# First part of a fused attention and feed-forward block: another order of normalisation, transposes and weight folds, and the last addition of the keys moved from TensorE and ScalarE to VectorE

**Profiler page.** One profiled execution on the slowest core, in us unless ns is written; L12 is line 12 of the kernel. 1 busy time (PEld: TensorE's weight loads), 2 busy tenths in 40 slices (PEclk: granted clock), 3 DMA queues, 4 the chain that ended last, 5 costly groups with the idle time before them and its releaser, 6 DMA issues.

```text
span 950.5 us, 22579 instructions; the slowest of 8 cores (947.2 to 950.5 us)
## 1 busy us (share of the span) xinstructions
PE 888.5 (93%) x8411; PEld 381.3 (40%) x8411; DVE 600.9 (63%) x785; ACT 495.5 (52%) x658; POOL 238.6 (25%) x294
## 2 busy tenths in 40 slices
PE   4999999999999999999999989999999999998894
PEld 2544444333333333333333334444444444443331
DVE  6644455978888889889888834335342533256756
ACT  2573334543333333332323257777777678867771
POOL 1121100244443434434434321112110411021003
PEclk8899999999999999999999999999999999999998
DMA  8997500002131221312213111020201623035544
GB/s 248 240 197 106 78 2 1 1 12 34 24 45 23 33 35 23 45 24 34 34 23 46 23 24 23 14 35 3 34 5 33 79 30 52 2 88 171 164 137 157
DMA packets 39593, 56.61 MB, mean 60 GB/s; under 512 B 3392, under 2 KB 23872, under 8 KB 39488
## 3 DMA queue, kind: packets, MB, share of 16 engines
q0 software_dynamic: 18336, 27.62, 20.3%
q1 hardware_dynamic: 21152, 27.55, 9.8%
HBM read 74.39 MB, written 8.39 MB: 87 GB/s over the span
## 4 chain that ended last, share of the span: by engine, by line
PE 72%; DVE 11%; issue 6%; ACT 4%; POOL 3%; DMA 2%; DVEq 0%; SPq 0%; ACTq 0%; POOLq 0%
PE PS L824 71%; DVE mp L1186 4%; DVE mp L1196 2%; DVE LY L1255 2%; DMA vS<-x 2%; POOL LY L791 1%; DVE Dc L1267 1%; ACT pT L1440 1%; POOL Dc L791 1%; ACT Dc L1423 1%; DVE hbuf L1299 1%; PE PS L886 1%; DVE hbuf L1310 1%; POOL hbuf L769 0%; ACT xnT L1440 0%
## 5 line engine op out<-in xcount | busy, mean ns | idle before, releaser
L824 PE MATMUL PS<-xnT,ring 128*128 128x512 bf16 x1536 | 358.4, 382 | 4.4 <-ACT pT L1473 2.2
L1186 DVE TENSOR_REDUCE mp<-PS 128x8 bf16<-128x1024 f32 x240 | 281.5, 1219 | 57.9 <-PE PS L824 57.0
L824 PEld LDWEIGHTS PS<-xnT,ring 128*128 128x128 bf16 x1536 | 140.4, 98 | 183.0 <-issue 34.4
L1440 ACT ACTIVATE pT<-PS 128x1024 bf16<-128x1024 f32 (+1 forms) x192 | 180.1, 992 | 35.9 <-PE PS L824 35.3
L824 PE MATMUL PS<-hbuf,ring 128*128 128x512 bf16 x768 | 187.1, 380 | 2.9 <-ACT pT L1476 1.1
L769 POOL TENSOR_TENSOR hbuf<-pT 128x512 bf16<-128x512 bf16 x84 | 96.3, 1147 | 191.2 <-ACT pT L1476 191.2
L1473 ACT ACTIVATE pT<-PS 128x512 bf16<-128x512 f32 x96 | 57.4, 598 | 124.5 <-PE PS L824 124.4
L1476 ACT ACTIVATE pT<-PS 128x512 bf16<-128x512 f32 x96 | 57.3, 597 | 124.5 <-PE PS L824 124.3
L824 PEld LDWEIGHTS PS<-hbuf,ring 128*128 128x128 bf16 x768 | 65.5, 97 | 89.1 <-issue 28.0
L824 PE MATMUL PS<-qT,kT 32*128 32x256 bf16 (+2 forms) x1280 | 86.3, 278 | 13.6 <-DVE hbuf L1299 6.4
L1267 DVE COPY Dc<-PS 128x512 f32<-128x512 f32 x32 | 22.1, 692 | 115.7 <-PE PS L824 115.2
(11 more groups left out here) (99 smaller groups left out, 794.0 us busy)
## 6 DMA issues: line engine op xcount, KB each, us to landing
hbuf<-xT SPq DMA_DIRECT2D x32, 256.0 KB, 6.0
out<-hbuf SPq DMA_DIRECT2D x32, 256.0 KB, 2.9
ring<-wg POOLq DMA_DIRECT2D x24, 256.0 KB, 3.9
ring<-wu POOLq DMA_DIRECT2D x24, 256.0 KB, 4.0
hbuf<-wqkv POOLq DMA_DIRECT2D x24, 256.0 KB, 9.9
ring<-wd POOLq DMA_DIRECT2D x24, 256.0 KB, 5.6
hbuf<-x SPq DMA_DIRECT2D x8, 512.0 KB, 9.3
vS<-x SPq DMA_DIRECT2D x8, 512.0 KB, 14.8
```

Of the source, the lines that this page charges most:

```text
L824: return pe.matmul(out, lhsT, rhs, start=start, stop=stop, skip_group_check=True)
L1186: ve.tensor_reduce(block_max[:, 2 * hp:2 * hp + 2, at:at + 4], pair(k).rearrange("p (h b k) -> p h b k", h=2, b=4), AX.X, ALU.max).then_in ...
L1440: sc.activation(probs(n)[:, hp * 1024:(hp + 1) * 1024].rearrange("p (h q) -> p h q", h=2)[:, :, 0:N], PS[:, b * 512:(b + 2) * 512].rearran ...
```

**Old kernel.**

| quantity | before |
|---|---|
| measured, median of 3 | 952.36 us |
| the profiled execution, its own time | 952.34 us |
| span of its slowest core (the eight: 947.2 to 950.5) | 950.5 us |
| TensorE busy, share of the span | 888.5 us, 93% |
| VectorE / ScalarE / GpSimd busy | 600.9 / 495.5 / 238.6 us |
| granted TensorE clock, 22 to 30 us | 0.50 |
| granted TensorE clock, 32 to 900 us | 1.00 |
| DMA engines' busy share, 5 to 70 us | 0.93 to 1.07 |
| TensorE busy, 160 to 300 us (VectorE) | 133.16 of 140 us (115.50) |
| first square roots of tiles 2 and 3 end | 16.41 us |
| scaled tiles 2 and 3 (VectorE, both) | 20.56 us, for 1.54 us |
| bias matmuls (12 in fp32, at clock 0.50) | 23.28 us, for 2.66 us |

**Computes.**

```python
xn = layernorm(x)                       # mean and variance over the 1024 channels
q, k, v = split(xn @ c_attn_w.T + c_attn_b)          # 16 heads of 64
q_lat = q @ q2l_w.T + q2l_b                          # 64 -> 32 for each head
k_lat = k @ kv2l_w.T + kv2l_b ; v_lat = v @ kv2l_w.T + kv2l_b
q_lat = q_lat * cos + rotate_half(q_lat) * sin
k_lat = k_lat * cos + rotate_half(k_lat) * sin
q_for_k = q_lat @ wqk_w.T + wqk_b
att = softmax(causal(q_for_k @ k_lat.T * L ** -0.5))
s = (att @ v_lat @ l2o_w.T + l2o_b) @ cproj_w.T + cproj_b
h = silu(xn @ wg.T) * (xn @ wu.T)                    # 3072 wide, int weights / 127
x = x + s * silu(h @ wd.T)
```

**Patch.** Six things change. Tiles 2 and 3 are scaled as soon as their square roots are there, ahead of the statistics of tile 4; later statistics, gate and up items are regrouped, with 9 and 4 filler matmuls ("WM") where there were 6 and 3. The second and third pairs of gate and up weights are issued when tiles 3 and 6 have landed, not tiles 4 and 7. From the fourth group of roots on, ScalarE carries out a small Sqrt ahead of the wait for the statistics and a small Silu behind the roots. Between tiles 12 to 15 each fold now lies elsewhere between transposes and gate or up items, and the first units of q and k are placed differently. For the keys, the identity matmul that added k times cos in PSUM is gone; VectorE adds it while it copies bank 7 to kT, in place of the ScalarE copy, and a semaphore of its own (kadd_v) counts those. Of the first 16 value matmuls, 8 now lie behind the last rotation unit's matmuls and not ahead of them.

```diff
--- before.py
+++ after.py
@@ -164,18 +164,18 @@
     def one(kind, ht, ch):
         return [("one", kind, ht, ch)]
 
-    out = ev("S", 0, 1) + root(0) + ev("S", 2) + scaled(0) + ev("T", 0, 1) + [("WM", 6)]
-    out += ev("S", 3) + root(1) + ev("S", 4) + scaled(1) + ev("T", 2, 3) + [("B",)]
-    out += ev("S", 5) + root(2) + ev("S", 6) + scaled(2) + ev("S", 7) + root(3)
-    out += ff(0, 0) + ev("T", 4, 5) + ev("S", 8) + scaled(3) + one("G", 1, 0) + ev("T", 6, 7)
-    out += ev("S", 9) + one("U", 1, 0) + [("WM", 3)] + ff(0, 1) + ev("S", 10, 11)
+    out = ev("S", 0, 1) + root(0) + ev("S", 2) + scaled(0) + ev("T", 0, 1) + [("WM", 9)]
+    out += ev("S", 3) + root(1) + scaled(1) + ev("T", 2, 3) + [("B",)]
+    out += ev("S", 4, 5) + root(2) + ev("S", 6) + scaled(2) + ev("S", 7) + root(3)
+    out += scaled(3) + ff(0, 0) + ev("T", 4, 5) + ff(1, 0) + ev("T", 6, 7) + [("WM", 4)]
+    out += ev("S", 8, 9, 10, 11) + ff(0, 1)
     out += one("G", 1, 1) + root(4) + one("U", 1, 1) + ev("S", 12) + scaled(4) + ff(2, 0)
     out += ev("T", 8, 9) + ev("S", 13, 14) + one("G", 2, 1) + ev("T", 10, 11) + ev("S", 15)
     out += one("U", 2, 1) + one("G", 0, 2) + root(5) + one("U", 0, 2) + scaled(5) + [("BV",)]
-    out += ff(1, 2) + ev("w", 0) + one("G", 2, 2) + ev("T", 12, 13) + ev("w", 1)
-    out += one("U", 2, 2) + ev("T", 14, 15) + ev("w", 2) + one("G", 0, 3) + ev("w", 3)
-    out += one("U", 0, 3) + ev("q", 0) + ev("w", 4) + ev("q", 1) + ff(1, 3) + ev("w", 5)
-    out += ev("q", 2) + ev("w", 6) + ev("q", 3) + one("G", 2, 3) + ev("w", 7) + one("U", 2, 3)
+    out += ff(1, 2) + ev("w", 0) + ev("T", 12, 13) + ev("w", 1) + one("G", 2, 2)
+    out += ev("T", 14, 15) + ev("w", 2) + one("U", 2, 2) + ev("w", 3) + ff(0, 3)
+    out += ev("w", 4) + ev("q", 0) + ff(1, 3) + ev("w", 5) + ev("q", 1)
+    out += ev("w", 6) + ev("q", 2) + ff(2, 3) + ev("w", 7) + ev("q", 3)
     for n in range(4, 12):
         out += [("w", 4 + n), ("q", n)]
     for n in range(12, 16):
@@ -330,8 +330,9 @@
                 plan.append(("R", e[1] - 1))
         else:
             plan.append(e)
-    emit(first, 16)
+    emit(first, 8)
     plan.append(("R", 15))
+    emit(first, 8)
     weight = [1.0 for b in BURSTS]
     kept = 8
     per = (sum(size[q[0]] for q in first) - kept) / sum(weight)
@@ -426,11 +427,25 @@
 READ_NO = {u[0]: n for n, u in enumerate(READS_67)}
 
 
+def by_vector(what):
+
+    return what not in range(NT) and what[0] == "k"
+
+
+def reads_of(n):
+
+    first = READS_67[:n]
+    return (sum(not by_vector(w) for w, _ in first), sum(by_vector(w) for w, _ in first))
+
+
 def free_67(what):
 
     n = READ_NO[what]
     before = [m for m in range(n) if READS_67[m][1] == READS_67[n][1]]
-    return before[-1] + 1 if before else 0
+    if not before:
+        return False, 0
+    return by_vector(READS_67[before[-1]][0]), reads_of(before[-1] + 1)[
+        by_vector(READS_67[before[-1]][0])]
 
 
 
@@ -617,6 +632,7 @@
         qk_v = sem("qk_v")
         rope_mm = sem("rope_mm")
         ev_67 = sem("ev_67")
+        kadd_v = sem("kadd_v")
 
         full = [sem("full%d" % b) for b in range(7)]
         done = [sem("done%d" % b) for b in range(7)]
@@ -654,7 +670,7 @@
 
         def chunk_read(ch):
 
-            return READ_NO[4 * ch + 3] + 1
+            return reads_of(READ_NO[4 * ch + 3] + 1)[0]
 
         def last_fold(g):
 
@@ -746,10 +762,10 @@
             po.wait_ge(x_in[0], 16)
             weight(0)
             weight(1)
-            po.wait_ge(x_in[4], 16)
+            po.wait_ge(x_in[3], 16)
             weight(2)
             weight(3)
-            po.wait_ge(x_in[7], 16)
+            po.wait_ge(x_in[6], 16)
             weight(4)
             weight(5)
             po.dma_start(out=cb[:, 128:NCB], in_=dram["cb"][:, 128:NCB]).then_inc(cb_in, 16)
@@ -865,22 +881,25 @@
                                  ct == 0, ct == NCT - 1)
                     ins.then_inc(qk_mm, 1)
 
+            def wait_67(what):
+
+                vector, count = free_67(what)
+                if count:
+                    pe.wait_ge(kadd_v if vector else ev_67, count)
+
             def rope(u):
                 qc, qs, kc, ks = rot[u % 2]
                 pe.wait_ge(qk_v, 4 * u + 2)
-                pe.wait_ge(ev_67, free_67(("q", u)))
+                wait_67(("q", u))
                 mm(bank(6), cst("wqk1"), qc, True, False)
                 mm(bank(6), cst("wqk2"), qs, False, True).then_inc(rope_mm, 1)
                 pe.wait_ge(qk_v, 4 * u + 4)
-                if free_67(("k", u)):
-                    pe.wait_ge(ev_67, free_67(("k", u)))
-                mm(bank(7), cst("ident"), kc, True, False)
-                mm(bank(7), cst("perm"), ks, False, True).then_inc(rope_mm, 1)
+                wait_67(("k", u))
+                mm(bank(7), cst("perm"), ks).then_inc(rope_mm, 1)
 
             def turn(tt):
                 pe.wait_ge(nrm_v, tt + 1)
-                if free_67(tt):
-                    pe.wait_ge(ev_67, free_67(tt))
+                wait_67(tt)
                 out = bank(6 + tt % 2).bitcast(BF16)
                 for ct in range(NCT):
                     ins = pe.transpose(out[:, ct * 128:(ct + 1) * 128],
@@ -964,7 +983,8 @@
                 b = BURSTS[n]
                 if n == 0:
                     pe.wait_ge(qk_v, 64)
-                    pe.wait_ge(ev_67, len(READS_67))
+                    pe.wait_ge(ev_67, reads_of(len(READS_67))[0])
+                    pe.wait_ge(kadd_v, reads_of(len(READS_67))[1])
                 else:
 
                     if n >= 2:
@@ -1144,6 +1164,7 @@
                 ve.wait_ge(tab_in[ch], 32)
                 if u >= 2:
                     ve.wait_ge(rope_mm, 2 * (u - 1))
+                    ve.wait_ge(kadd_v, u - 1)
                 ve.wait_ge(qk_mm, 2 * u + 1)
                 b = bank(2 + 2 * (u % 2))
                 ve.scalar_tensor_tensor(qc, b, bqk[:, g:g + 1], cos_f[:, sl], ALU.add, ALU.mult
@@ -1156,6 +1177,13 @@
                                         ALU.add, ALU.mult).then_inc(qk_v, 1)
                 ve.scalar_tensor_tensor(ks, b, bqk[:, 4 + g:5 + g], sins_f[:, sl],
                                         ALU.add, ALU.mult).then_inc(qk_v, 1)
+
+            def add_keys(u):
+                g, ch = UNITS[u]
+                sl = slice(g * T + ch * 512, g * T + (ch + 1) * 512)
+                ve.wait_ge(rope_mm, 2 * u + 2)
+                ve.wait_ge(qk_v, 4 * u + 3)
+                ve.tensor_tensor(kT[:, sl], rot[u % 2][2], bank(7), ALU.add).then_inc(kadd_v, 1)
 
             def product(ht, ch):
 
@@ -1329,6 +1357,8 @@
                     scale(e[1])
                 elif e[0] == "Q":
                     tables(e[1])
+                elif e[0] == "R":
+                    add_keys(e[1])
                 elif e[0] == "M":
                     if BURSTS[e[1]][0] == "o":
                         halves(e[1])
@@ -1378,9 +1408,13 @@
 
             def roots(b):
                 tt, n = ROOTS[b]
+                if b >= 3:
+                    sc.activation(st[:, 16 * tt + 15:16 * tt + 16], cfc("eps"), AF.Sqrt)
                 sc.wait_ge(stat_v, 3 * (tt + n))
                 sc.activation(st3[:, tt:tt + n, 14:15], st3[:, tt:tt + n, 13:14], AF.Sqrt,
                               bias=cfc("eps")).then_inc(root_s, 1)
+                if b >= 3:
+                    sc.activation(st[:, 16 * tt + 31:16 * tt + 32], cfc("eps"), AF.Silu)
 
             def turn_read(tt):
                 sc.wait_ge(turn_mm, tt + 1)
@@ -1401,8 +1435,6 @@
                 sc.wait_ge(rope_mm, 2 * u + 1)
                 sc.activation(qT[:, sl], bank(6), AF.Identity, bias=cfc("wqkb")
                               ).then_inc(ev_67, 1)
-                sc.wait_ge(rope_mm, 2 * u + 2)
-                sc.activation(kT[:, sl], bank(7), AF.Identity).then_inc(ev_67, 1)
 
             sc.wait_ge(cf_in, 16)
             sc.activation(st[:, 15:16], cfc("eps"), AF.Sqrt)
```

**Forecast.** TensorE, busy 93% of the span, was taken to bound the kernel. The terms 3 + 2.5 + 3.4 + 1.0 sum to 9.9 us, of which 9.4 were expected: 943.0 us, between 939.0 and 948.0.

**Outcome.** The kernel needs nearly the same time, 0.19% more.

The changed kernel takes 954.39 us (median of 20 runs) beside 952.64 for the kernel before: a ratio of 1.0019, with a 95% interval of 1.0012 to 1.0027. It is slower by about 1.8 us; the forecast was 9.4 us faster. The profiled execution took 953.91 us, with a span of 952.2 us on its slowest core.

What follows compares the result with a forecast made beforehand.

Steps and rivals of the forecast that it cites:

- the identity matmul: In the keys' rotation units: dropping one of four matmuls saves 0.21 us each, 16 times, 3.4 us.
- the start: First 25 us, where TensorE waits for data: tiles 2 and 3 scaled and transposed sooner, 3 us taken for all of it.
- the forecast 22.7: Start of the first gate item on TensorE: near 22.7 us instead of 25.80.
- The weights issued sooner: At the start: they delay the loads of tiles 4 to 7 on saturated DMA engines, so 3 us is taken.
- the folds and transposes: Gate item moved off the last transposes removes 1.60 us, folds two of three 0.66 us waits: 2.5 us, something kept back.
- the last key read: Value matmuls placed over the last key read remove a TensorE wait of 1.04 us, counted as 1.0 us.
- VectorE kept up, as was said: VectorE adds 16 operations of about 0.65 us beside 3.04 us in a unit of 4.78, so should keep up.
- The way in which it was said to end slower: Sooner weights hold tiles 4 to 7, clock stays half for 32 matmuls, VectorE's additions come late every unit: about 956 us.
- The chance of 0.03: Chance given to a slower kernel, beside 0.93 for faster and 0.04 for the same.

**Why the prediction was wrong: the start lost 4.0 us where 3 were to be won, and the table loads were left out.**

**The main cause.** The changed kernel is slower because its new start and its early table loads cost more than its other half gains. The other half alone, with the start and the tables as before, took 945.52 us, a ratio of 0.9926 to the kernel before: about 7 us gained. The new start and the tables together then cost 8.9 us, up to the 954.39 us measured. As means of the eight cores between these two kernels the start is the largest part, 3.9 us; 2.0 us lie between it and the first scores, from the tables, and 1.8 us at and behind the first softmax steps. That makes 7.7 us; the profiled executions of the two, 953.91 and 946.28 us, lie 7.6 us apart.

**The start, forecast at 3 us sooner, came 4.0 us later.** That tiles 2 and 3 are scaled by about 18 us and the first gate item starts earlier was right; it started at 20.75 us, even before the forecast 22.7. The step that failed was to carry this on to the end of the start. It followed TensorE and VectorE and did not ask when ScalarE would read the result. ScalarE works through its list in order, and in both kernels the roots of tiles 6 and 7 stand ahead of the reads of the first gate and up banks. In the kernel before that cost little: the roots ended at 28.76 us and the gate item after that. Now the items ended at 26.05 us, the roots ran at 30.00, the bank was read at 31.72, and TensorE waited 3.29 us for it. In and around that wait the granted clock fell to 0.50, that is 1.2 GHz, and the next 16 matmuls took 6.35 us and not 3.62. With the reads put ahead of the roots (and with them VectorE's product ahead of the scaling of tiles 6 and 7), the wait was gone, the item ran in 3.62 us, the start was 4.2 us shorter, and the kernel took 948.89 us, 5.5 us less. The Trainium skill says the same of the order, on the page "PSUM — Partial Sum Buffer", under "Engine vs sequencer instructions": the queues of ScalarE, VectorE and GpSimd are strictly first in, first out. The trace agrees: of the 6.78 us for which ScalarE was idle ahead of the roots, the last 4 passed with both banks finished.

The lower clock is not what sets the changed kernel behind the kernel before. On the slowest core both ran for about 10 us of the start at the lower level: the changed one with a granted clock of 0.51, 0.88 and 0.62 over 21 to 24, 24 to 26 and 30 to 39 us, the one before with 0.86, 0.50 and 0.58 over 20 to 22, 22 to 30 and 30 to 32 us. What differs is TensorE's idle time up to the item of chunk 1, 15.70 against 11.98 us.

**The weights issued sooner were named as a cost and sized too small.** The forecast set them against nothing but a rounding of the 3 us. With the DMA engines at a share of 1.0, the load of tile 6 came late, and VectorE waited 2.29 us for it; with the old issue restored the transposes of tiles 4 and 5 started 2.8 us sooner, the start was 2.8 us shorter and the kernel took 951.65 us, 2.7 us less. So of the 4.0 us that the start lost against the kernel before, 2.8 go back with the issue of the weights alone; the 4.2 us of the reads behind the roots are what turned the earlier gate item into no gain. The two overlap. The same bytes bound the start from the other side: with the reads ahead, the old issue and no early tables together, the second item waited 2.27 us for its up weights, and the start gained 1.4 us, not 3.

**The early table loads were no term of the sum at all.** Two kernels with the old start that differ in nothing else took 949.17 us with them and 945.52 us without, 3.65 us. Of that, 2.04 us lie in the first part and are shown to be theirs: a table load of 1.28 us and a small Silu stand ahead of the read of an up bank, which needs no new table, and TensorE waited 1.25 and 1.15 us for it, where without them it waited not at all and 0.66 us. The other 1.8 us are the fall of the clock at the first softmax steps and 0.55 us behind it, of which more below. The Sqrt load that was to be hidden had nothing to gain: in the kernel before it already ran at 44.14 us, before the last statistics had ended at 44.50.

**The other terms were right.** The forecast was 2.5 us from the folds and transposes, 3.4 from the identity matmul, 1.0 from the last key read: 6.9 us. The stretch from the item of chunk 1 to the first scores fell from 122.00 to 114.93 us, 7.07 us. In rows, the waits of 1.60 us and of two times 0.66 us went and one of 0.47 us came, 2.45 us; the rotation matmuls of a unit took 0.81 and not 1.03 us, 16 times 0.22 or 3.5 us; and the wait of 1.04 us ahead of the scores went. It reached the end whole: about 7 us in the measured time. VectorE kept up, as was said; its 16 additions took 0.68 us each.

**The way in which it was said to end slower** (sooner weights hold tiles back, the clock stays at half for another 32 matmuls, the additions come late: 956 us) had the first two parts right, for 16 matmuls, and the third wrong. It left out the read behind the roots and the table loads, so that the time came within 2 us of it is in part luck. The chance of 0.03 given to a slower kernel was far too small for a start in which four engines and saturated DMA engines were reordered at once.

**What is not settled.** At the first softmax steps the granted clock fell to 0.50 for some us, at 1.4 us a core. It did so on 5, 2, 6 and 7 of eight cores in the four kernels with early tables (the changed one, with the reads ahead, with the old issue, with the old start), and on 0, 0, 0 and 2 in the four without. The waits of TensorE ahead of that point are the same to a few hundredths of a us in all, and the first scores to the second softmax step took 400.6 us in all. The last of them has the fall without the tables, so these are not needed for it. It is not the luck of one execution either: for the two kernels with the old start, the granted clock as a mean of the eight cores was 0.9884 to 0.9896 in all six executions with early tables and 0.9899 to 0.9906 in all four without. Whether the loads bring the fall, or only the time at which the pause comes (with them it comes 2.04 us later after the item of chunk 1), no run here shows. The Trainium skill, on the page "TensorE: Matmul & The Clock Gate", under "The HAM clock gate", says that the point where the clock rises varies from run to run of the same kernel; a fall that varies in the same way would fit 1.82 us of idle time ending sometimes with and sometimes without it. Another 0.6 us, from there to the end of the softmax stage, came on every core in three of the four kernels with early tables and in none without, and another 1.0 to 1.9 us on single cores in every kernel but the one before; their causes were not found.

**What to carry to other kernels.**

When work on one engine moves ahead, follow its result to the engine that must free the buffer, and read that engine's list from the top: what it waits for ahead of the read is the new bound. In this kernel a table load was best left right ahead of the function that needs it, as the operations between need no table; put ahead of a wait it hides only what was not hidden already. When DMA engines are saturated, a sooner issue of one load is a later arrival of another, and a pause of TensorE can be paid twice, in the wait (3.29 us here) and in the lower clock behind it (2.7 us).

**What the hardware showed that was not expected.**

Within a wait of TensorE of 3.29 us, with 1.87 us of idle time and 16 transposes ahead of it, the clock fell from 1.00 to 0.50, and that cost 2.7 us on the 16 matmuls behind it, nearly as much as the wait itself. A pause of 1.82 us with another of 0.39 us shortly before it sometimes did it too, at 1.4 us. A table load took 1.28 us, and the next operation of ScalarE started 0.01 us behind its end (49.38 and 50.67 us). The Trainium skill gives, on the page "ScalarE: Activation LUTs", under "What ACT_TABLE_LOAD costs", the same 1283 ns for the load, and about 1380 ns of drain with it; the first agrees with the trace, the second does not show here.
